# Softmax attention: the last one or two turned tiles of both heads go through one PSUM bank and one copy

## The chip, the cores and the metric

The kernel runs on one core of a Trainium2 chip. The metric is the time of one execution in microseconds (us) as the device gives it; a median of several runs is compared. The core has a matrix engine (PE, with its weight loads shown apart as PEld), a vector engine (DVE), a scalar engine (ACT), GpSimd (POOL) and a sync engine (SP), each with an instruction queue of its own that is worked off in order. They wait for each other by semaphores.

## What is computed

Six layers work on x of 2 x 1024 tokens with 128 channels. The change touches the fifth alone, a causal softmax attention with 16 heads of 64 channels behind a layer norm:

```python
qkv = jnp.einsum('bsm,qhdm->bqhsd', x, W_qkv)
qk_rot = qk * cos + _rotate_half(qk) * sin       # first 32 of the 64 channels of q and k
scores = jnp.einsum('bhqd,bhkd->bhqk', Q, K)
scores = jnp.where(causal, -jnp.inf, scores) / sqrt(DK)
attn = jax.nn.softmax(scores, axis=-1)
out = jnp.einsum('bhqk,bhkd->bhqd', attn, V)
return jnp.einsum('bsh,dh->bsd', out, W_o)
...
x = x + _L1_attn_ref(_layernorm(x, axis=-1), L1_attn_W_qkv, L1_attn_W_o)
```

## The kernel before

`softmax_attention_phase` works on two heads at a time: 8 pairs of heads, the middle ones in a hardware loop (`pairs`). A pair has 16 steps, 8 for each of the two batches; a step is one tile i of 128 query rows, of both heads. Within a batch (a phase, below) `ORDER` takes i as 7, 0, 6, 1, 5, 2, 4, 3, so that a large step (i of 4 or more) and a small one alternate. Row tile i has i+1 key tiles. I call the steps of a phase 0 to 7, and "head A" and "head B" the two heads of the pair.

The work of one step is spread over later ones. In step n, PE computes the scores of step n (`scores`, lines 1275 and 1280), multiplies the turned probabilities of step n-3 with v (`times_v`, L1314), turns head A of step n-2 (`turn(..., 0)`, L1296), does one other job (a projection with rope, L1244; of v, L1251; or an output projection "mix", L1323) and then turns head B of step n-2 (`turn(..., 1)`). DVE takes the row maxima of step n (L1477 for a large step, one for each head; L1482 for both heads of a small one), the inverse of the sums of step n-1 (L1486), copies odd quads (L1373), copies the product out (L1491) and in small steps does its part of the jobs (rope, L1460 and L1461; adding a mix, L1451). ACT takes the exponentials of step n (L1397), copies even quads (L1378), and scales head A of step n-1 (L1389); POOL scales head B (L1204) and does the rest of rope.

A quad is up to four 128x128 tiles of one head that PE turns into one of two PSUM banks (`turned[:, z % 2]`, z the number of the quad). One instruction then copies it to `probT`. Even z are copied by ACT, odd z by DVE. PE may write quad z when quad z-2, which had the same bank, is copied (`copied[z % 2]`). Before the change a phase has 24 quads, for steps 0 to 7: 4, 2, 4, 2, 4, 2, 4, 2. A row of five tiles (i = 4, step 6) has a quad of four and one of a single tile, for each head.

Where ACT copies is written out by hand: in a large step the first even quad lies between the exponentials of head A and head B, the second behind head B's; in a small step the even quads come behind both. DVE copies the first odd quad behind the row maxima and the inverse, then `copy_head`, then the second odd quad, and in a small step a job behind that.

Of the kernel before, what the change touches and what calls it, by code (L numbers as in the profile page):

```python
# [13 lines left out]
P = 128  # L14
# [990 lines left out]
def softmax_attention_phase(nc, s, d, tag):  # L1005
# [6 lines left out]
    N = len(STEPS)  # L1012
    PHASE = N // B
    NPROB, NTURNED = 4, 2
    TURN_LAG, PV_LAG = 2, 3

    QUADS, quad = [], 0
    for b, i in STEPS:
        parts = [(head, lo, min(lo + 4, i + 1)) for head in range(2) for lo in range(0, i + 1, 4)]
        QUADS.append([(quad + z, *part) for z, part in enumerate(parts)])  # L1020
        quad += len(parts)
    NQ = quad
# [5 lines left out]
    with ExitStack() as ctx:  # L1028
        def sem(name):
            return nc.alloc_semaphore(name=f"{tag}_{name}")  # L1030

        def sb(name, shape, dt=F32):
            return ctx.enter_context(nc.sbuf_tensor(f"{tag}_{name}", shape, dt))

        def ps(name, shape):
            return ctx.enter_context(nc.psum_tensor(f"{tag}_{name}", shape, F32))
# [9 lines left out]
        prob = sb("prob", [P, NPROB, 2, T])  # L1046
        probT = sb("probT", [P, NTURNED, 2, T])
# [3 lines left out]
        turned = ps("turned", [P, 2, 512])  # L1051
# [10 lines left out]
        inverse_done, scaled = sem("inverse_done"), [sem("first_scaled"), sem("second_scaled")]  # L1062
        turned_done, copied, pv_done = sem("turned_done"), [sem("even_copied"), sem("odd_copied")], sem("pv_done")
# [15 lines left out]
        def jobs_before(p, n):  # L1079
            return p * N + (NV - 2 + n) if not (isinstance(p, int) and p == 0 and n < PHASE) else NV + n  # L1080
# [147 lines left out]
        def _(pe):  # L1228
# [57 lines left out]
            def turn(p, n, of_head):  # L1286
                if isinstance(p, int) and p == 0 and n == 0:
                    pe.wait_ge(xT_done, NC)
                for z, head, lo, hi in QUADS[n]:
                    if head != of_head:  # L1290
                        continue
                    if lo == 0:
                        pe.wait_ge(scaled[head], p * N + (n + 1))
                    pe.wait_ge(copied[z % 2], p * (NQ // 2) + (z // 2 + COPIED0))
                    for kb in range(lo, hi):
                        mm = pe.transpose(turned[:, z % 2, P * (kb - lo):P * (kb - lo) + P],  # L1296
                                          prob[:, n % NPROB, head, P * kb:P * kb + P], s.ident[:, :])
                    mm.then_inc(turned_done, 1)

            def times_v(p, n):  # L1300
                b, i = STEPS[n]
                if n % PHASE == 0:
                    if b:
                        pe.wait_ge(projection_copied, jobs_before(p, NJ - 1) + 1)
                    elif isinstance(p, int) and p == 0:
                        pe.wait_ge(projection_copied, NV)
                    else:
                        pe.wait_ge(projection_copied, p * N + (NV - 2 - N + PHASE + NJ))
                pe.wait_ge(head_copied, p * N + (n + HEAD0))
                for z, head, lo, hi in QUADS[n][-2:]:  # L1310
                    pe.wait_ge(copied[z % 2], p * (NQ // 2) + (z // 2 + 1 + COPIED0))
                for kb in range(i + 1):
                    for head in range(2):
                        mm = pe.matmul(out[OWN[head], :], v[:, TB * b + kb, OWN[head]],  # L1314
                                       probT[:, n % NTURNED, head, P * kb:P * kb + P], start=(kb == 0), stop=(kb == i))
                mm.then_inc(pv_done, 1)
# [24 lines left out]
            def steps(p, before):  # L1341
                for n in iterations(p):
                    if p is not None:
                        scores(p, n)
                    if isinstance(p, int) and p == 0 and n == 0:
                        project(0, 0, "v", 1, 1, 0)
                        turn_input(2)
                        turn_input(3)
                    pair, m = lagging(p, before, n, PV_LAG)
                    if m is not None:  # L1350
                        times_v(pair, m)
                    turns, m_turn = lagging(p, before, n, TURN_LAG)
                    if m_turn is not None:
                        turn(turns, m_turn, 0)
                    if p is not None and has_job(p, n):
                        kind, number, phase = job_at(n)
                        if kind == "mix":
                            mix(*mixes(p, before, n), number, before_job(p, n))
                        else:
                            project(half_of(p, n), 1 - phase, kind, number, before_job(p, n), p + phase)  # L1360
                    if m_turn is not None:
                        turn(turns, m_turn, 1)
                if p is None:
                    for g in range(2):
                        mix(before, 1, g, LAST_JOBS + g)
# [1 line left out]
            pairs(pe, steps)  # L1367

        def copy_quad(eng, copy, p, n, quads):
            for z, head, lo, hi in quads:  # L1370
                eng.wait_ge(turned_done, p * NQ + (z + 1 + TURNED0))
                eng.wait_ge(pv_done, p * N + (n - NTURNED + 1 + PV0))
                copy(probT[:, n % NTURNED, head, P * lo:P * hi], turned[:, z % 2, 0:P * (hi - lo)]).then_inc(copied[z % 2], 1)  # L1373

        @block.scalar
        def _(act):
# [39 lines left out]
            def steps(p, before):  # L1416
                for n in iterations(p):
                    turns, m_turn = lagging(p, before, n, TURN_LAG)
                    evens = [z for z in QUADS[m_turn] if z[0] % 2 == 0] if m_turn is not None else []
                    done, last = lagging(p, before, n, 1)  # L1420
                    opening = isinstance(p, int) and p == 0 and n == 0
                    if p is not None:
                        exp(p, n, 0)
                        if not large(n):
                            exp(p, n, 1)
                    if opening:
                        round_input(2)
                    if large(n):
                        copy_quad(act, copy, turns, m_turn, evens[:1])
                    if p is not None and large(n):  # L1430
                        exp(p, n, 1)
                    if opening:
                        keep_input(2)
                        round_input(3)
                        keep_input(3)
                    copy_quad(act, copy, turns, m_turn, evens[1:] if large(n) else evens)
                    if last is not None:
                        scale(done, last)
                    if p is not None and has_job(p, n) and job_at(n)[0] == "v":
                        _, g, phase = job_at(n)  # L1440
                        copy_v(half_of(p, n), 1 - phase, g)
# [675 lines left out]
def program(nc, d, out):  # L2117
    with ExitStack() as ctx:
        def sb(name, shape, dt=F32):
# [36 lines left out]
        steps = [lambda g: ternary_ffn_phase(nc, s, g), lambda g: decay_attention_phase(nc, s, d, g),  # L2156
                 lambda g: ternary_ffn_phase(nc, s, g), lambda g: expert_ffn_phase(nc, s, d, g, 0),
                 lambda g: softmax_attention_phase(nc, s, d, g), lambda g: expert_ffn_phase(nc, s, d, g, 1)]
        used_up = nc.snapshot_sems()
        for n, step in enumerate(steps[:STAGES]):  # L2160
# [35 lines left out]
```

## Time and profile before

| | |
|---|---|
| median of 3 runs | 1429.05 us (1425.07 to 1429.61) |
| the profiled execution's own time | 1433.79 us |
| its span in the trace | 1432.0 us |
| PE, DVE, ACT, POOL busy, share of the span | 88%, 71%, 59%, 42% |
| softmax attention, about | 570 us to 1190 us of the span |
| one phase of it (one batch of one pair; there are 16) | 38.45 us |

The start of the exponentials of step 0 comes back every 38.3 to 38.6 us from 612 us on, so one phase can stand for all. The rows below are mainly those of the phase whose step 0 begins at 801.50 us; the next one begins at 839.98 us. Start and duration of a row are from one execution. The end of a matmul is modelled, and matmuls overlap, so the time between two starts says more than a duration.

### The profile page before, as it was taken

The numbers are of one execution on the slowest core, as the hardware profiler recorded it, in microseconds if no ns is written. First come the engines' busy times: TensorE is split into PE (matmuls) and PEld (weight loads), VectorE is DVE, ScalarE is ACT, GpSimd is POOL, SyncE is SP. The second block draws the span as 40 slices with busy tenths as digits, with TensorE's granted clock in tenths as the row PEclk, the third lists the DMA queues.
The fourth block names the chain that finished last, engine by engine and source line by source line (L and its number), as shares of the span: only waits on it lengthen the run. The fifth ranks groups of instructions, "written<-read, shape, count | busy, mean of one in ns | idle before, by whom it ended". The sixth has DMA issues, their size and how long they took to land. (4 is left out here: it accounts for less than half of the span.)

```text
span 1432.0 us, 28072 instructions
## 1 busy us (share of the span) xinstructions
PE 1258.7 (88%) x9088; PEld 917.8 (64%) x9088; DVE 1015.2 (71%) x2104; ACT 849.2 (59%) x1644; POOL 603.9 (42%) x614
## 2 busy tenths in 40 slices
PE   3877689697999997899999999999999986999998
PEld 2722556485777774566666666766676665677776
DVE  4737568568699998566666666666666655599997
ACT  2435254255687783666656666666666664588775
POOL 1336433133344433555545454545455523134441
PEclk9968689798899998999999999999999998799999
DMA  4000000000233320000000000000000000133332
GB/s 159 1 0 0 0 2 2 1 1 8 107 114 113 117 96 23 7 1 7 4 4 4 4 4 0 7 0 7 0 7 0 2 3 1 78 111 110 110 110 66
DMA packets 18487, 49.88 MB, mean 35 GB/s; under 512 B 2514, under 2 KB 9042, under 8 KB 14418
## 3 DMA queue, kind: packets, MB, share of 16 engines
q1 hardware_dynamic: 18420, 49.01, 9.9%
q8 instruction: 39, 0.64, 0.2%
q14 instruction: 28, 0.23, 0.1%
HBM read 47.67 MB, written 1.33 MB: 34 GB/s over the span
## 5 line engine op out<-in xcount | busy, mean ns | idle before, releaser
L1397 ACT ACTIVATE layer_prob<-layer_score,layer_neg_max 128x1024 f32<-128x1024 f32 (+7 forms) x256 | 188.9, 742 | 208.2 <-DVE layer_neg_max L1477 147.3
L1204 POOL TENSOR_TENSOR layer_prob<-layer_prob,layer_inverse 128x1024 f32<-128x1024 f32 (+7 forms) x128 | 147.0, 1148 | 302.4 <-DVE layer_inverse L1486 302.4
L1373 DVE COPY layer_probT<-layer_turned 128x384 f32<-128x384 f32 (+1 forms) x192 | 93.0, 484 | 171.9 <-PE layer_turned L1296 171.9
L1901 ACT ACTIVATE layer_h<-layer_up,raw 128x512 f32<-128x512 f32 x272 | 185.1, 683 | 49.9 <-PE layer_up L1787 40.0
L1296 PE MATMUL layer_turned<-ident,layer_prob 128*128 128x128 f32 x1152 | 177.2, 282 | 34.8 <-ACT layer_probT L1378 31.7
L1931 DVE TENSOR_TENSOR layer_gated<-layer_h,layer_gate 128x512 f32<-128x512 f32 x210 | 175.4, 845 | 17.0 <-DMA layer_gate<-layer_gate_rows 8.0
L1296 PEld LDWEIGHTS layer_turned<-ident,layer_prob 128*128 128x128 f32 x1152 | 125.6, 141 | 78.2 <-ACT layer_probT L1378 38.7
L1941 DVE TENSOR_TENSOR layer_h_lo<-layer_gated,layer_h_hi 128x512 fp32r<-128x512 f32 x210 | 168.8, 805 | 0.0
L1275 PE MATMUL layer_score<-layer_k,layer_q 64*128 64x512 f32 (+3 forms) x768 | 161.7, 526 | 3.7 <-DVE layer_q L1531 2.8
L1314 PE MATMUL layer_out<-layer_probT,layer_v 128*64 128x128 f32 x2304 | 154.0, 278 | 9.6 <-ACT layer_probT L1378 5.2
L1879 ACT ACTIVATE layer_h_hi<-layer_gated 128x512 fp32r<-128x512 f32 x210 | 131.6, 628 | 45.2 <-DVE layer_gated L1931 43.7
L1477 DVE TENSOR_REDUCE layer_neg_max<-layer_score 128x1 f32<-128x1024 f32 (+3 forms) x128 | 124.6, 1016 | 28.9 <-PE layer_score L1280 28.9
L1314 PEld LDWEIGHTS layer_out<-layer_probT,layer_v 128*64 128x64 f32 x2304 | 123.7, 136 | 21.6 <-issue 6.5
L1785 PE MATMUL layer_up<-layer_n_hi,layer_w_hi 128*128 128x512 f32 x272 | 123.5, 454 | 1.8 <-ACT layer_gatesT L1863 0.7
L1727 POOL TENSOR_TENSOR layer_w_hi<-raw,layer_zeros 128x256 fp32r<-128x256 f32 x68 | 66.9, 984 | 120.6 <-DMA raw<-in_experts 120.6
L1378 ACT ACTIVATE layer_probT<-layer_turned 128x512 f32<-128x512 f32 (+1 forms) x192 | 104.1, 542 | 22.4 <-PE layer_turned L1296 22.3
L1787 PE MATMUL layer_up<-layer_n_hi,layer_w_lo 128*128 128x512 f32 x272 | 109.5, 403 | 0.0
L1786 PE MATMUL layer_up<-layer_n_lo,layer_w_hi 128*128 128x512 f32 x272 | 109.5, 402 | 0.0
L1275 PEld LDWEIGHTS layer_score<-layer_k,layer_q 64*128 64x128 f32 x768 | 64.5, 188 | 58.9 <-issue 50.5
L1389 ACT ACTIVATE layer_prob<-layer_prob,layer_inverse 128x1024 f32<-128x1024 f32 (+7 forms) x128 | 99.5, 777 | 0.0
L1808 PE MATMUL layer_acc<-layer_h_hi,layer_w_hi 128*128 128x512 f32 x238 | 98.2, 412 | 1.5 <-DVE layer_h_lo L1941 0.6
L1810 PE MATMUL layer_acc<-layer_h_hi,layer_w_lo 128*128 128x512 f32 x238 | 94.9, 399 | 0.0
(267 smaller groups left out, 2485.0 us busy)
## 6 DMA issues: line engine op xcount, KB each, us to landing
layer_gate<-layer_gate_rows SPq DMA_DIRECT2D x30, 1024.0 KB, 4.6
raw<-in_experts SPq DMA_DIRECT2D x34, 257.0 KB, 2.7
rope<-in_rope SPq DMA_DIRECT2D x1, 2048.0 KB, 8.1
layer_w_in<-in_attn_in SPq DMA_DIRECT2D x8, 128.0 KB, 2.0
out<-x SPq DMA_DIRECT2D x1, 1024.0 KB, 5.1
layer_w_in<-in_attn_in SPq DMA_DIRECT2D x8, 64.0 KB, 1.8
layer_w_out<-in_attn_out SPq DMA_DIRECT2D x8, 64.0 KB, 1.7
maa_w<-in_maa_w SPq DMA_DIRECT2D x1, 320.0 KB, 7.8
```

Of the source, the lines that this page charges most:

```text
L1204: pool.tensor_tensor(row, row, inverse[:, n, 1:2].to_broadcast([P, P * (STEPS[n][1] + 1)]), ALU.mult).then_inc(scaled[1], 1)
L1275: pe.matmul(score[:, base + at:base + upto], q[OWN[head], b, P * i:P * i + P], k[OWN[head], b, at:upto], start=True, stop=(upto < cols), s ...
L1296: mm = pe.transpose(turned[:, z % 2, P * (kb - lo):P * (kb - lo) + P], prob[:, n % NPROB, head, P * kb:P * kb + P], s.ident[:, :])
L1314: mm = pe.matmul(out[OWN[head], :], v[:, TB * b + kb, OWN[head]], probT[:, n % NTURNED, head, P * kb:P * kb + P], start=(kb == 0), stop=(k ...
L1397: act.activation(prob[:, n % NPROB, head, 0:P * (i + 1)], score[:, at:at + P * (i + 1)], ACT.Exp, bias=neg_max[:, n, head:head + 1], accum ...
L1477: dve.tensor_reduce(neg_max[:, n, head:head + 1], score[:, at:at + cols], AX_X, ALU.max, negate=True)\
L1785: pe.matmul(slot, w_hi[:, parity, cols], n_hi[:, k, :], start=True, stop=False)
L1786: pe.matmul(slot, w_hi[:, parity, cols], n_lo[:, k, :], start=False, stop=False)
L1879: act.activation(h_hi[:, u, :], (h if shared(e) else gated)[:, u % RING, :], ACT.Copy).then_inc(hi_done, 1)
L1901: act.activation(h[:, u % RING, :], up[:, u % RING, :], ACT.Gelu, bias=raw[:, parity, u % 2:u % 2 + 1])\
L1931: dve.tensor_tensor(to, h[:, u % RING, :], gate[:, parity, 512 * (u // 2):512 * (u // 2) + 512], ALU.mult)\
L1941: dve.tensor_tensor(h_lo[:, u, :], (h if shared(e) else gated)[:, u % RING, :], h_hi[:, u, :].bitcast(F32), ALU.subtract).then_inc(lo_done, 1)
```

## The change

The rest of a row that does not fill a quad, when it is one or two tiles, is no longer turned for each head in a quad of its own. Both heads' rests go into one quad (two or four tiles), behind all full quads of the step. This quad is turned in PE's `turn(..., 1)`, behind the job, and waits for the scaling of both heads. One copy with two runs of columns takes it to `probT`. A rest of three tiles is treated as before, as are the copy's conditions and the order of everything else.

Quads of steps 0 to 7 then: 4, 1, 4, 1, 3, 2, 3, 2, in all 20 in a phase. Since the parity of z decides who copies, the engines swap some quads. Copies of each turned row, in tiles (A, B: one head; AB: shared):

| turned row | before: ACT | before: DVE | after: ACT | after: DVE |
|---|---|---|---|---|
| 0 (8 tiles) | A4, B4 | A4, B4 | A4, B4 | A4, B4 |
| 1 (1 tile) | A1 | B1 | AB2 | |
| 2 (7 tiles) | A4, B4 | A3, B3 | A3, B3 | A4, B4 |
| 3 (2 tiles) | A2 | B2 | | AB4 |
| 4 (6 tiles) | A4, B4 | A2, B2 | A4, AB4 | B4 |
| 5 (3 tiles) | A3 | B3 | B3 | A3 |
| 6 (5 tiles) | A4, B4 | A1, B1 | B4 | A4, AB2 |
| 7 (4 tiles) | A4 | B4 | A4 | B4 |

```diff
     QUADS, quad = [], 0
     for b, i in STEPS:
-        parts = [(head, lo, min(lo + 4, i + 1)) for head in range(2) for lo in range(0, i + 1, 4)]
+        left = (i + 1) % 4 if (i + 1) % 4 < 3 else 0
+        full = i + 1 - left
+        parts = [((head,), lo, min(lo + 4, full)) for head in range(2) for lo in range(0, full, 4)]
+        if left:
+            parts.append(((0, 1), full, i + 1))
         QUADS.append([(quad + z, *part) for z, part in enumerate(parts)])
...
-                for z, head, lo, hi in QUADS[n]:
-                    if head != of_head:
+                waited = []
+                for z, heads, lo, hi in QUADS[n]:
+                    if heads[-1] != of_head:
                         continue
-                    if lo == 0:
-                        pe.wait_ge(scaled[head], p * N + (n + 1))
+                    for head in heads:
+                        if head not in waited:
+                            pe.wait_ge(scaled[head], p * N + (n + 1))
+                            waited.append(head)
                     pe.wait_ge(copied[z % 2], p * (NQ // 2) + (z // 2 + COPIED0))
-                    for kb in range(lo, hi):
-                        mm = pe.transpose(turned[:, z % 2, P * (kb - lo):P * (kb - lo) + P],
-                                          prob[:, n % NPROB, head, P * kb:P * kb + P], s.ident[:, :])
+                    for part, head in enumerate(heads):
+                        for kb in range(lo, hi):
+                            at = P * (part * (hi - lo) + kb - lo)
+                            mm = pe.transpose(turned[:, z % 2, at:at + P], prob[:, n % NPROB, head, P * kb:P * kb + P], s.ident[:, :])
                     mm.then_inc(turned_done, 1)
...
-            for z, head, lo, hi in quads:
+            for z, heads, lo, hi in quads:
                 eng.wait_ge(turned_done, p * NQ + (z + 1 + TURNED0))
                 eng.wait_ge(pv_done, p * N + (n - NTURNED + 1 + PV0))
-                copy(probT[:, n % NTURNED, head, P * lo:P * hi], turned[:, z % 2, 0:P * (hi - lo)]).then_inc(copied[z % 2], 1)
+                cols = P * (hi - lo)
+                if len(heads) == 1:
+                    to, turned_at = probT[:, n % NTURNED, heads[0], P * lo:P * hi], turned[:, z % 2, 0:cols]
+                else:
+                    to = probT[:, n % NTURNED, :, P * lo:P * hi]
+                    turned_at = turned[:, z % 2, 0:2 * cols].rearrange("p (h c) -> p h c", h=2)
+                copy(to, turned_at).then_inc(copied[z % 2], 1)
```

## Rows read from the trace of the kernel before

**Rows 1.** The page, busy us (share of the span) xinstructions.

```profile
PE 1258.7 (88%) x9088; PEld 917.8 (64%) x9088; DVE 1015.2 (71%) x2104; ACT 849.2 (59%) x1644; POOL 603.9 (42%) x614
```

**Rows 2.** Busy time by engine in 600 us of softmax attention, last the granted clock.

```profile
586.00:1186.00 600.00, 555.79 (x5298) 410.23 (x5296) 379.67 (x831) 377.18 (x847) 299.46 (x256) 1.00 0.01 4
```

**Rows 3.** PE's waits in these 600 us: us in total, times, longest.

```profile
PE layer_turned L1296 <- ACT layer_probT L1378: 31.1, 47, 1.6
PE layer_out L1314 <- ACT layer_probT L1378: 4.6, 15, 0.3
```

**Rows 4.** Timeline of PE, steps 0 and 1: start us, us, instruction, idle before.

```profile
804.83 0.48 PE L1244 MATMUL layer_projected<-layer_x_hi,layer_w_hi 128*128 128x512 f32 x1
...
805.37 0.40 PE L1244 MATMUL layer_projected<-layer_x_hi,layer_w_lo 128*128 128x512 f32 x1
806.69 0.77 PE L1296 MATMUL layer_turned<-ident,layer_prob 128*128 128x128 f32 x5 [0.92 <-ACT layer_probT L1378]
807.39 0.49 PE L1275 MATMUL layer_score<-layer_k,layer_q 64*128 64x128 f32 x4
...
808.27 1.31 PE L1314 MATMUL layer_out<-layer_probT,layer_v 128*64 128x128 f32 x20 [0.31 <-ACT layer_probT L1378]
...
809.93 0.47 PE L1244 MATMUL layer_projected<-layer_x_hi,layer_w_hi 128*128 128x512 f32 x1
```

**Rows 5.** Timeline of DVE, steps 0 and 1.

```profile
803.60 2.36 DVE L1477 TENSOR_REDUCE layer_neg_max<-layer_score 128x1 f32<-128x1024 f32 x2 [0.64 <-PE layer_score L1280]
...
805.94 0.27 DVE L1373 COPY layer_probT<-layer_turned 128x128 f32<-128x128 f32 x1
...
808.10 0.42 DVE L1482 TENSOR_REDUCE layer_neg_max<-layer_score 128x2 f32<-128x256 f32 x1 [0.31 <-PE layer_score L1280]
...
809.11 0.74 DVE L1461 STREAM_SHUFFLE layer_by_sin<-layer_projected 128x512 f32<-128x512 f32 x1
```

**Rows 6.** Timeline of ACT, step 0: its copy between the exponentials.

```profile
806.05 0.59 ACT L1378 ACTIVATE layer_probT<-layer_turned 128x512 f32<-128x512 f32 x1
```

**Rows 7.** Copies by size, 573 to 1150 us: busy us, mean ns | idle before.

```profile
L1373 DVE COPY layer_probT<-layer_turned 128x512 f32<-128x512 f32 x44 | 30.1, 685 | 36.6 <-PE layer_turned L1296 36.6
L1373 DVE COPY layer_probT<-layer_turned 128x256 f32<-128x256 f32 x45 | 18.8, 417 | 47.4 <-PE layer_turned L1296 47.4
L1378 ACT ACTIVATE layer_probT<-layer_turned 128x512 f32<-128x512 f32 x132 | 78.6, 595 | 9.7 <-PE layer_turned L1296 9.6
L1378 ACT ACTIVATE layer_probT<-layer_turned 128x128 f32<-128x128 f32 x15 | 4.2, 278 | 7.2 <-PE layer_turned L1296 7.2
```

**Rows 8.** Timeline of DVE, a copy that PE waits for, step 2.

```profile
817.33 0.69 DVE L1373 COPY layer_probT<-layer_turned 128x512 f32<-128x512 f32 x1 [1.03 <-PE layer_turned L1296]
```

**Rows 9.** Timeline of PE: who waits for that copy, step 3; then steps 4 and 6.

```profile
818.17 1.97 PE L1314 MATMUL layer_out<-layer_probT,layer_v 128*64 128x128 f32 x32 [0.16 <-DVE layer_probT L1373]
...
825.64 0.99 PE L1296 MATMUL layer_turned<-ident,layer_prob 128*128 128x128 f32 x7 [0.61 <-ACT layer_probT L1378]
...
833.31 1.06 PE L1323 MATMUL layer_projected<-layer_w_out,layer_headT 128*128 128x128 f32 x8
834.48 0.87 PE L1296 MATMUL layer_turned<-ident,layer_prob 128*128 128x128 f32 x6
835.28 1.13 PE L1275 MATMUL layer_score<-layer_k,layer_q 64*128 64x512 f32 x4
```

**Rows 10.** Timeline of DVE, steps 3 and 4.

```profile
822.42 0.74 DVE L1461 STREAM_SHUFFLE layer_by_sin<-layer_projected 128x512 f32<-128x512 f32 x1
823.05 1.80 DVE L1477 TENSOR_REDUCE layer_neg_max<-layer_score 128x1 f32<-128x768 f32 x2
...
824.85 0.54 DVE L1373 COPY layer_probT<-layer_turned 128x384 f32<-128x384 f32 x1
```

**Rows 11.** Timeline of ACT: scaling in step 3, the copy in step 6.

```profile
820.60 1.03 ACT L1389 ACTIVATE layer_prob<-layer_prob,layer_inverse 128x896 f32<-128x896 f32 x1
...
833.84 0.59 ACT L1378 ACTIVATE layer_probT<-layer_turned 128x512 f32<-128x512 f32 x1
```

More of the change, by code:

```diff
@@ L1309, in times_v @@
                 pe.wait_ge(head_copied, p * N + (n + HEAD0))
-                for z, head, lo, hi in QUADS[n][-2:]:
+                for z, heads, lo, hi in QUADS[n][-2:]:
                     pe.wait_ge(copied[z % 2], p * (NQ // 2) + (z // 2 + 1 + COPIED0))
```

## The prediction

> **What bounds the kernel now.** I read the page first, for which engine to look at. PE is busy for 88% of the span, DVE for 71, ACT for 59 [rows 1]. The layers differ, so I then cut out softmax attention, the only one that changes. In 600 us of it PE is busy 555.8 us, DVE 379.7 and ACT 377.2, at a granted clock of 1.00, which is the full 2.4 GHz [rows 2]. So PE sets the pace, and the two engines that copy have over a third of their time to spare. A copy that is left out buys nothing by itself: 220 us of spare time on each engine swallow it. It counts where PE waits for a copy. That is the third view, PE's waits: 31.1 us in 47 waits before turning, and 4.6 us before the product with v [rows 3]. Forty-seven waits in 15.6 phases are three in each phase.
>
> The fourth view is the timeline of one phase, engine by engine, since all 16 phases repeat within 0.2 us. The three waits before turning all stand before the turning of head B: of row 6 in step 0 (0.92 us, to 806.69) [rows 4], of row 2 in step 4 (0.61 us, to 825.64) [rows 9], and of row 0 in step 2 (the shortest of the three). A fourth, of row 4 in step 6, is too short for the list (from the modelled end of the mix to 834.48, 0.11 us) [rows 9]. All four have one cause. Head B's first quad needs bank 0, and ACT empties it only behind the exponential of head A, which waits for the row maximum of the scores just made: ACT's copy ends at 806.05 + 0.59 = 806.64, and PE starts at 806.69 [rows 4, 6]. The handover from ACT to PE is thus 0.05 us; from DVE it may be as much as 818.17 - 818.02 = 0.15 us [rows 8, 9].
>
> **The change, step by step.** The 72 turned tiles of a phase stay, and so does PE's own work; a transpose costs about 0.1 us of PE (six take 834.48 to 835.28, five 806.69 to 807.39: the difference is 0.10 to the rounding of the rows, and 0.2 lies around them) [rows 4, 9]. I use 0.11, since 0.80 and 0.70 are each rounded from two starts, and the first tile of a burst costs more than a later one. What moves is which bank, which copy and when. I follow the phase and write each gain as PE's lead on the old time.
>
> Step 0, row 6 (A4, then B4 on ACT, AB2 on DVE). PE turns four tiles of A instead of five, so the rope projection starts 0.11 earlier than 804.83, and PE is through with it at 805.37 + 0.23 - 0.11 = 805.49 (0.23 from start to start, as from the matmul before it) [rows 4]. B4 now has the bank that ACT emptied a step ago, so PE turns it at once: the 0.92 us wait is gone from there. AB2 is next, and it needs the bank of A4, which now DVE copies. DVE's row maxima begin at 803.60, and its first copy stands at 805.94; of 512 columns it takes 0.67 to 0.69 instead of 0.27 and ends at 806.61 [rows 5, 7]. With a handover of 0.05 to 0.15, PE starts AB2 at 806.66 to 806.76, I take 806.71. The wait is not removed, it comes behind other work: five tiles used to follow it, now two. These take 0.70 - 3 x 0.11 = 0.37, so the scores of step 1 start at 807.08 instead of 807.39 [rows 4]. Gain 0.31 (0.26 to 0.36).
>
> Step 1. Behind these scores the product of row 6 waited until 808.27 for ACT's second copy [rows 4]. Now it needs B4 (ACT, done by about 806.7) and AB2 (DVE: turned at about 807.25, copied in 0.42, done at 807.67, with the handover 807.8) [rows 7]. That alone would be a lead of 0.47. But what is late next is the rope projection of step 1. It needs DVE's shuffle of the job before, at 809.11 + 0.74 = 809.85, and PE takes it at 809.93 [rows 4, 5]. This DVE work starts with the row maxima at 808.10, which the scores release, so it moves by the 0.31 of the scores and no more. A lead of 0.31 is left. DVE's new copy ends 0.1 to 0.2 us before these row maxima (at 807.8 now), which is its cover; past that, each 0.1 us costs 0.1 us.
>
> Step 2. Row 0 keeps its four quads and engines, and its wait: everything shifts by 0.31, nothing is won.
>
> Steps 3 and 4. PE turns both tiles of row 1 behind the job instead of one on each side. The job before it waits for DVE's shuffle in any case, so the scores of step 4 come 0.11 later than they would. DVE loses a copy (0.28 us in front of its rope) and takes the maxima when the scores are there instead of behind the shuffle, 823.05 [rows 10]; the two make about 0 (+0.05 to -0.1). In step 4 row 2 has DVE copy A4 and ACT A3. DVE's copy starts at 824.85 and takes 0.67, not 0.54: 825.52, and PE can start B4 at 825.57 to 825.67, against 825.64 now [rows 9, 10]. No gain: one engine's queue replaces the other's, both behind the same row maxima. ACT's copy of row 1 comes about 1 us later, with the scaling of head A of row 2 behind it in its queue, now done at 821.63 [rows 11]. It would end at 822.8, and PE asks for it at about 823.3, 0.5 us later: covered.
>
> Step 5. Four tiles behind the job instead of two and two. One DVE copy of 0.69 instead of 0.42 is done well before PE asks for it in step 6. Nothing.
>
> Step 6, row 4 (A4 and AB4 on ACT, B4 on DVE). PE turns four tiles of A instead of six, starts the mix 0.22 earlier, and B4 needs no wait. AB4 needs ACT's copy, 833.84 + 0.59 = 834.43, at about the moment when PE is through with B4 (834.4 to 834.5), so it starts at 834.48 like the six tiles of before [rows 9, 11]. Four tiles follow instead of six: the scores of step 7 start at 835.28 - 0.22 = 835.06. Gain 0.2. Step 7 (row 5) has one copy on each engine as before and shifts as a whole; PE's wait there is for the add of the job before, which follows the scores.
>
> **Sum.** 0.31 + 0 + 0.2 = 0.5 us a phase, 16 phases: 8 us. Against the profiled execution's 1433.8 us that is 1425.8, a ratio of 0.9944; against the median of 1429.05 us it is **1421 us**.
>
> **Bounds of what the trace doesn't show.** A copy with two runs of columns stands nowhere. Its floor is one run of the same size (0.42 us for 256 columns on DVE), its ceiling two copies of half size (0.15 us more, the fixed part of DVE's rows: 0.417 - 2 x 0.134, where 0.134 is the difference of the sizes by tile) [rows 7]. At the ceiling the cover of step 1 is just used up: 0 to -0.1 us a phase. I take the floor, as 256 columns in one instruction are nearest to it. A phase has four waits for a bank fewer on PE's queue. No row prices a wait that is already met; between 0 and the 0.05 us of a handover each, that is up to 0.2 us a phase, 3 us. I count 0. Of the handovers and step 4 together, 0.15 us a phase either way is open, 2.4 us.
>
> **The rivals.** First, *the copies count in full*: 64 copies fewer at a fixed part of 0.15 us (DVE) to 0.17 (ACT, 0.278 - 0.106) [rows 7] are 10 to 11 us, or the waits of steps 0, 1 and 6 go as a whole: (0.92 + 0.31 + 0.11) x 16 = 21 us [rows 4, 9]. The time would be 1408 to 1418. For it speaks that the page of waits names just these copies; against it that AB2 still waits for a copy that starts at the same 805.94.
>
> Second, *no change*: PE is bound by its work and the remaining waits move. If the scores of step 1 lead by only 0.1, and step 6 by 0.1, 3 us are left: 1426. For it: AB2 needs head A's quad to be emptied and both heads turned, and is released later than B1 alone was. The Trainium skill (Perfetto Trace Analysis, section Optimizing Scalar/DVE Operations) speaks for this rival: grouping into larger operations helps if the engine is saturated, and if it isn't but makes others wait, breaking up may get work done sooner. By that rule this change would gain nothing.
>
> Third, *slower*, by one chain: ACT in steps 3 and 4. Its copy of row 1 now waits for both tiles behind the job, the scaling of row 2 stands behind it, and PE waits for that scaling before it turns row 2. The cover is 0.5 us. From there on, each us costs one on PE, 16 times: for 0.3% slower it must eat the 0.5 us won and 0.3 more, so it must come 1.3 us later than I worked out: 1434. Against it: the pieces are all in the rows, and they leave 0.5 us.
>
> A fourth, that the change does nothing because rests are rare, can be excluded by counting: four of the eight rows have one.
>
> **Chances.** The forecast (gain of 4.3 to 11 us) 0.55; the first rival 0.09; no change, within 0.3%, 0.26; slower 0.10. About 0.3% (4.3 us) is what a measurement of this kernel can tell from no change, as its own runs spread by that much. So faster 0.64, same 0.26, slower 0.10. The forecast's own range is 1418 to 1425. With the other cases the range is 1412 to 1430 us.
>
> **What would show it.** In step 0, PE should turn six tiles in two bursts, with a wait of 0.6 to 0.8 us before the last two, released by DVE's copy (L1373), no longer by ACT. Step 2's wait should stand unchanged, step 4's be about 0.6 and name DVE. The product of step 1 should start about 0.4 to 0.5 us earlier, the rope projection behind it only 0.3. A phase should take 37.95 us instead of 38.45. ACT should lose about 1 us a phase, DVE gain 0.6. Wrong would be a phase over 38.3 or under 37.6 us, a new wait for scaled rows before L1296, or row maxima (L1482) that start behind a copy instead of behind the scores.

## The result and the profile after

| | before | after |
|---|---|---|
| median | 1429.05 us (5 runs, 1425.07 to 1434.53) | 1420.01 us (5 runs, 1419.52 to 1420.76) |
| the profiled execution's own time, span | 1433.79, 1432.0 | 1420.76, 1419.0 |
| softmax attention, from the first scores to the end of the last mix | 629.6 us | 620.7 us |
| one phase | 38.45 us | 37.90 us |

The ratio is 0.9929, 95% interval 0.9909 to 0.9948: 9.0 us faster, where 8 were forecast (1421). The two medians are of whole executions; the stage and the phase are read from one profiled execution of each kernel. The profile answers [rows 1] with this line of its page:

```profile
PE 1253.4 (88%) x9088; PEld 913.7 (64%) x9088; DVE 1032.1 (73%) x2072; ACT 838.3 (59%) x1612; POOL 605.4 (43%) x614
```

DVE and ACT have 32 instructions fewer each. ACT is 10.9 us less busy, DVE 16.9 us more. Of that the copies to `probT` are 17.5 us less on ACT (104.1 to 86.6) and 10.2 more on DVE (93.0 to 103.2), 1.1 and 0.6 us a phase, as forecast; what makes up the rest no view here takes apart. It costs nothing, as PE still sets the pace: in the windows view (us; busy us and instructions of PE, PEld, DVE, ACT, POOL; granted clock, DMA) PE is now busy for 548.6 of 584 us, 93.9%, where it was 92.6% [rows 2].

```profile
586.00:1170.00 584.00, 548.63 (x5222) 406.40 (x5223) 392.51 (x791) 364.00 (x806) 296.51 (x254) 1.00 0.01 4
```

Over the whole stage, from its first scores to its last mix, the same view shows where the time went, before and then after:

```profile
566.36:1195.96 629.60, 576.31 (x5428) 423.73 (x5428) 394.77 (x863) 388.01 (x867) 306.86 (x262) 0.99 0.01 3
```

```profile
567.75:1188.47 620.72, 576.59 (x5428) 425.50 (x5428) 411.77 (x831) 378.54 (x835) 306.51 (x262) 0.99 0.01 3
```

PE does the same work, 576.3 and 576.6 us with 5428 matmuls each. What fell is the time in which it does nothing, from 53.3 to 44.1 us, at the same granted clock (0.99).

PE's waits in 586 to 1170 us, the view of [rows 3]:

```profile
PE layer_turned L1305 <- DVE layer_probT L1387: 17.9, 30, 1.4
PE layer_turned L1305 <- ACT layer_probT L1392: 7.8, 17, 1.1
PE layer_out L1322 <- DVE layer_probT L1387: 2.5, 16, 0.2
```

Two of the three waits a phase before turning now name DVE, and the product's wait for ACT is gone. The waits for copies are 28.2 us in 15.4 phases. Before, they were 38.2 us in 15.6: the two of [rows 3] and this one:

```profile
PE layer_out L1314 <- DVE layer_probT L1373: 2.5, 16, 0.2
```

Timeline of PE after, steps 0 and 1, against [rows 4] (step 0 begins at 799.83 here, at 801.50 there):

```profile
799.83 1.99 PE L1279 MATMUL layer_score<-layer_k,layer_q 64*128 64x512 f32 x8
...
803.83 0.60 PE L1305 MATMUL layer_turned<-ident,layer_prob 128*128 128x128 f32 x4
805.09 0.41 PE L1305 MATMUL layer_turned<-ident,layer_prob 128*128 128x128 f32 x2 [0.66 <-DVE layer_probT L1387]
805.43 0.49 PE L1279 MATMUL layer_score<-layer_k,layer_q 64*128 64x128 f32 x4
...
806.11 1.31 PE L1322 MATMUL layer_out<-layer_probT,layer_v 128*64 128x128 f32 x20
...
807.94 0.50 PE L1248 MATMUL layer_projected<-layer_x_hi,layer_w_hi 128*128 128x512 f32 x1
```

Head B's four tiles follow the job at once, and the shared two wait 0.66 us. The scores of step 1 come 5.60 us after those of step 0 instead of 5.89, the product 6.28 instead of 6.77, the projection 8.11 instead of 8.43. DVE in the same steps, against [rows 5]:

```profile
801.93 2.35 DVE L1491 TENSOR_REDUCE layer_neg_max<-layer_score 128x1 f32<-128x1024 f32 x2 [1.63 <-PE layer_score L1284]
...
804.27 0.67 DVE L1387 COPY layer_probT<-layer_turned 128x512 f32<-128x512 f32 x1
...
805.54 0.42 DVE L1387 COPY layer_probT<-layer_turned 128x256 f32<-128x256 f32 x1 [0.40 <-PE layer_turned L1305]
806.14 0.42 DVE L1496 TENSOR_REDUCE layer_neg_max<-layer_score 128x2 f32<-128x256 f32 x1 [0.18 <-PE layer_score L1284]
...
807.15 0.73 DVE L1475 STREAM_SHUFFLE layer_by_sin<-layer_projected 128x512 f32<-128x512 f32 x1
```

The copy of the shared quad (two runs of columns) takes 0.42 us and ends 0.18 us of idle time before the next row maxima. The shuffle ends at 807.88 and PE's projection starts at 807.94: this is the chain that keeps the product's larger lead from counting.

In step 6 PE turns head B's four tiles and the shared four as one burst:

```profile
832.01 1.07 PE L1305 MATMUL layer_turned<-ident,layer_prob 128*128 128x128 f32 x8
833.01 1.13 PE L1279 MATMUL layer_score<-layer_k,layer_q 64*128 64x512 f32 x4
```

The copy that frees the shared quad's bank ends at 832.37, before PE is through with the first four:

```profile
831.78 0.59 ACT L1392 ACTIVATE layer_probT<-layer_turned 128x512 f32<-128x512 f32 x1
```

**What the change did not do.** The profiled spans differ by 13.0 us, the softmax stages by 8.9. What is ahead of the stage took 1.4 us more, and the last layer, whose code is the same, 5.5 us less. A stretch of 74 us of it, from 10 us behind the stage on, before, then after, in the windows view:

```profile
1206.00:1230.00 24.00, 23.39 (x94) 18.39 (x94) 17.06 (x86) 17.68 (x28) 6.25 (x11) 0.75 0.04 12
1230.00:1280.00 50.00, 47.73 (x179) 34.73 (x179) 37.95 (x56) 33.83 (x57) 14.29 (x18) 0.90 0.28 104
```

```profile
1198.50:1222.50 24.00, 21.20 (x102) 15.85 (x102) 19.47 (x91) 18.30 (x30) 7.38 (x12) 0.93 0.05 13
1222.50:1272.50 50.00, 49.03 (x199) 36.37 (x200) 40.78 (x56) 37.47 (x65) 18.25 (x20) 1.00 0.31 109
```

Behind a stretch in which PE does little (3.14 us busy in the 10 us before, in both), the clock was granted at 0.75 and 0.90 of full speed in the one execution and at 0.93 and 1.00 in the other: 273 matmuls against 301 in the same 74 us. So I compare the stage below, beside the whole time.

### The profile page after: what moved, and what is told of

It is laid out like the page before. It is cut to its first block and busy times, and to the rows that moved or that the text cites. A ratio compares the mean times of both kernels' runs of the same rounds, so it can differ in the third digit from the quotient of the medians.

```text
span 1419.0 us, 27884 instructions
## 1 busy us (share of the span) xinstructions
PE 1253.4 (88%) x9088; PEld 913.7 (64%) x9088; DVE 1032.1 (73%) x2072; ACT 838.3 (59%) x1612; POOL 605.4 (43%) x614
## 5 line engine op out<-in xcount | busy, mean ns | idle before, releaser
L1305 PE MATMUL layer_turned<-ident,layer_prob 128*128 128x128 f32 x1152 | 172.1, 279 | 27.5 <-DVE layer_probT L1387 18.3
L1387 DVE COPY layer_probT<-layer_turned 128x512 f32<-128x512 f32 (+2 forms) x160 | 103.2, 645 | 106.0 <-PE layer_turned L1305 106.0
L1392 ACT ACTIVATE layer_probT<-layer_turned 128x512 f32<-128x512 f32 (+2 forms) x160 | 86.6, 542 | 51.4 <-PE layer_turned L1305 50.4
L1824 PE MATMUL layer_acc<-layer_h_hi,layer_w_lo 128*128 128x512 f32 x238 | 93.9, 394 | 0.0
```

The costliest lines, as they stand in the source:

```text
L1305: mm = pe.transpose(turned[:, z % 2, at:at + P], prob[:, n % NPROB, head, P * kb:P * kb + P], s.ident[:, :])
```

## The experiments

Each run was timed beside the kernel before on the same chip, in three groups on three chips. The kernel before took 1433.73 us beside large_only, small_only, two_copies and dve_between, 1432.67 beside dve_between_row2, act_first, dve_between_job and both_early_job, and 1429.74 beside job_only and before_act_first. So compare times in us inside a group, and ratios or stages across groups. Outside the softmax stage, where all twelve kernels have the same code, their profiled executions took 793.1 to 802.4 us: a ratio can be off by some tenths of a per cent for reasons that lie outside the change, and the stage is the sharper measure. The step times are read from PE's timeline, from the start of the scores of a step to those of the next, in the seventh phase of 16; the stage is as in the table above.

| kernel | ratio (95%) | steps 0 to 7, us | phase | stage |
|---|---|---|---|---|
| before | 1 | 5.89 3.84 5.99 3.99 5.35 4.09 4.63 4.70 | 38.49 | 629.6 |
| the change | 0.9929 (0.9909 to 0.9948) | 5.60 3.83 5.99 4.09 5.19 4.13 4.34 4.70 | 37.88 | 620.7 |
| large_only | 0.9901 (0.9883 to 0.9919) | 5.60 3.84 5.99 4.00 5.34 4.09 4.42 4.70 | 37.98 | 620.9 |
| small_only | 0.9973 (0.9961 to 0.9985) | 5.89 3.85 5.99 4.09 5.19 4.13 4.56 4.70 | 38.41 | 629.2 |
| two_copies | 0.9905 (0.9887 to 0.9923) | 5.61 3.85 5.99 4.10 5.19 4.13 4.34 4.70 | 37.91 | 620.8 |
| dve_between | 0.9881 (0.9861 to 0.9900) | 4.77 4.87 6.00 4.10 4.65 4.21 4.34 4.70 | 37.64 | 615.2 |
| dve_between_row2 | 0.9854 (0.9833 to 0.9875) | 5.60 3.85 5.99 4.10 4.65 4.20 4.34 4.70 | 37.44 | 613.6 |
| act_first | 0.9857 (0.9838 to 0.9877) | 5.61 3.84 5.52 4.11 5.19 4.13 4.30 4.70 | 37.41 | 613.3 |
| job_only | 0.9925 (0.9909 to 0.9941) | 5.61 3.77 5.99 4.02 5.19 4.13 4.34 4.64 | 37.69 | 618.0 |
| dve_between_job | 0.9808 (0.9789 to 0.9827) | 4.78 4.34 5.99 4.04 4.65 4.21 4.34 4.64 | 37.00 | 606.3 |
| both_early_job | 0.9755 (0.9740 to 0.9771) | 4.78 4.34 5.52 4.11 4.65 4.21 4.31 4.64 | 36.56 | 599.5 |
| before_act_first | 0.9856 (0.9832 to 0.9880) | 5.34 4.55 5.51 4.06 4.70 4.09 4.31 4.70 | 37.26 | 610.1 |

In some kernels phases of two kinds take turns, and the seventh is the longer one. Step 4 takes 5.35 and 5.25 us where row 2's quads are as before (before, large_only). With DVE's early copy in step 0, steps 0 and 1 take 4.77 and 4.88 or 4.74 and 4.80. In before_act_first, step 0 takes 5.34 or 5.25 and step 4 4.70 or 4.62.

### Sharing in the large rows alone, in the small rows alone

```diff
-        left = (i + 1) % 4 if (i + 1) % 4 < 3 else 0
+        left = (i + 1) % 4 if (i + 1) % 4 < 3 and i >= 4 else 0
```

> Rests are shared in the large rows alone (6 and 5 tiles), so 32 of the 64 copies go. My theory, that the time comes from the two stalls of PE on ACT's copy in steps 0 and 6: both stay gone. Step 0 takes 5.60 us instead of 5.89 and step 6 4.34 instead of 4.63, the rest as in the kernel before, so a phase is 38.45 - 0.58 = 37.87 us and the time 1419 to 1421 us, as with the whole change. If the copies as such count (fewer fixed parts on ACT and DVE), half the gain is left: about 1424.5 us.

1419.85 us, and a stage of 620.9 us: the whole gain of the stage, with half of the saved copies. Step 0 came as expected; step 6 is 4.42, not 4.34. The ratio is 0.9901, 13.9 us, of which the stage accounts for 8.7.

```diff
-        left = (i + 1) % 4 if (i + 1) % 4 < 3 else 0
+        left = (i + 1) % 4 if (i + 1) % 4 < 3 and i < 4 else 0
```

> Rests are shared in the small rows alone (1 and 2 tiles), the other 32 copies. My theory: steps 0 and 6 keep 5.89 and 4.63 us. Step 3 gets 0.1 us longer (both tiles of row 1 are turned behind the job), step 4 up to 0.15 shorter (row 2's quads change engines): a phase of 38.35 to 38.5 us, a time within 0.2% of the kernel before, 1426 to 1430. If the copies as such count, half the gain is there: about 1424.5 us.

1429.84 us beside 1433.73 of the kernel before. The stage lost 0.4 us, as my theory had it; the other half of the copies is worth next to nothing. The whole time is 0.27% shorter, clear of the noise (0.9961 to 0.9985), and the stage accounts for a tenth of that. The rest, 3.5 us, lies outside the stage, as about 5 us do for large_only and two_copies. The clock at the start of the last layer differs between executions; whether it does so systematically between programs stays open.

Step 6 was a surprise in both: 0.21 with the large rows, 0.07 with the small ones, 0.29 with both. In large_only, PE's timeline and then ACT's have it:

```profile
830.09 1.14 PE L1305 MATMUL layer_turned<-ident,layer_prob 128*128 128x128 f32 x8
831.16 1.13 PE L1279 MATMUL layer_score<-layer_k,layer_q 64*128 64x512 f32 x4
```

```profile
829.94 0.59 ACT L1392 ACTIVATE layer_probT<-layer_turned 128x512 f32<-128x512 f32 x1
```

The eight tiles take 1.07 us from start to start here, and in the profile after only 1.00 (832.01 to 833.01): ACT's copy ends at 830.53, when PE has just got through head B's four, so I take it that the shared four still lose 0.07 there. In the profile after, ACT starts its exponential 0.86 us after the row maxima start, here 0.94, and the copy is there in time. In small_only it is 0.86 too (832.73 to 833.59), which fits its 0.07. In both kernels ACT has no copy in step 5, as the shared quad of row 3 is DVE's; why the exponential then starts 0.08 us sooner no run shows.

### One quad, two copies

```diff
-                copy(to, turned_at).then_inc(copied[z % 2], 1)
+                if len(heads) == 2:
+                    copy(to[:, 0, :], turned_at[:, 0, :])
+                    copy(to[:, 1, :], turned_at[:, 1, :]).then_inc(copied[z % 2], 1)
+                else:
+                    copy(to, turned_at).then_inc(copied[z % 2], 1)
```

> The change with the shared quad turned as one, but copied by two instructions, one for each head, of which the second hands the bank back: the number of copies is again that of the kernel before (384), banks, engines and PE's order are those of the change. My theory: nearly nothing is lost, 0 to 0.1 us a phase in step 1 (DVE's second instruction eats the cover ahead of the row maxima) and 0 elsewhere: 1420 to 1422 us. If the smaller number of copies is what counts, the time goes back to about 1429 us.

1420.34 us, a stage of 620.8 us, and every step as in the change to 0.02 us. This is the run that settles it: with 384 copies, as many as before, the whole gain is there, so it doesn't come from copies saved. What it comes from is read from the timeline: the order in which PE fills the two banks lets head B's four tiles go at once and leaves two tiles behind the wait instead of five. The sharing, the order and the swap of the copying engines come together in all of these kernels; no run changes one of them alone.

### DVE's copy between the row maxima

The change, with DVE's loop of row maxima in large steps altered (`between`: head A's first quad is DVE's):

```diff
+                    between = p is not None and large(n) and odds[:1] and odds[0][1:3] == ((0,), 0)
                     if p is not None:
                         for heads in ((0,), (1,)) if large(n) else ((0, 1),):
                             row_max(p, n, heads)
+                            if between and heads == (0,):
+                                copy_quad(dve, dve.tensor_copy, turns, m_turn, odds[:1])
...
-                    copy_quad(dve, dve.tensor_copy, turns, m_turn, odds[:1])
+                    if not between:
+                        copy_quad(dve, dve.tensor_copy, turns, m_turn, odds[:1])
```

> The change, and in a large step DVE copies its first quad between the row maxima of the two heads instead of behind both, where that quad is the first of head A (rows 6 and 2, turned in steps 0 and 4). My theory, that PE's remaining wait there is only the place of the copy in DVE's queue: step 4 gets 0.4 to 0.55 us shorter (5.19 to about 4.7), while step 0 with step 1 gains 0 to 0.3, since the rope projection of step 1 then waits for a chain through the exponential of head B. Time 1408 to 1413 us. The rival, that the maxima of head B, 0.6 us later, hold ACT and then PE up by as much: 1418 to 1424 us.

1417.85 us, outside the 1408 to 1413 of my theory and just under its rival's 1418; large_only took 1419.85 on the same chip. The stage is 5.5 us shorter than with the change. Step 4 gave 0.54, as expected, and step 5 took 0.08 back. But step 0 gave 0.83 and step 1 took 1.04 back (0.86 and 0.96 in the other kind of phase): together a loss of 0.1 to 0.2 us, where I had a gain of 0 to 0.3. Timeline of PE, then of DVE, in step 1:

```profile
803.25 1.31 PE L1322 MATMUL layer_out<-layer_probT,layer_v 128*64 128x128 f32 x20 [0.81 <-DVE layer_probT L1387]
...
805.42 0.50 PE L1248 MATMUL layer_projected<-layer_x_hi,layer_w_hi 128*128 128x512 f32 x1 [0.27 <-DVE layer_by_sin L1475]
```

```profile
802.69 0.41 DVE L1387 COPY layer_probT<-layer_turned 128x256 f32<-128x256 f32 x1
803.02 0.42 DVE L1496 TENSOR_REDUCE layer_neg_max<-layer_score 128x2 f32<-128x256 f32 x1
803.79 0.17 DVE L1500 RECIPROCAL layer_inverse<-layer_total 128x2 f32<-128x2 f32 x1 [0.35 <-ACT layer_prob L1411]
804.02 0.69 DVE L1474 TENSOR_TENSOR layer_by_cos<-layer_projected,rope 128x512 f32<-128x512 f32 x1
```

Two new waits stand in place of the one removed. The product waits 0.81 us for the shared quad, whose copy now stands behind head B's maxima; the projection waits for DVE's rope, which stands behind the inverse, which waits 0.35 us for ACT's exponential of head B. That exponential comes later because DVE's copy now stands ahead of head B's maxima, so the rival's mechanism is at work here. In step 4 it costs little: 0.54 less 0.08 stayed. Further runs take this apart. For row 2 alone (`STEPS[m_turn][1] == 6` as the condition):

> As the run before (DVE's first quad copied between the row maxima of head A and head B), but for row 2 alone, that is in step 4; step 0 stays as in the change. The last run showed step 4 at 4.65 us instead of 5.19, step 5 at 4.21 instead of 4.13, but step 1 at 4.8 to 4.9 instead of 3.84, which ate step 0's 0.83. My theory: each step keeps its own effect, a phase takes 37.90 - 0.54 + 0.08 = 37.44 us, the softmax stage 7 us less than with the change, time 1411 to 1414 us. The rival, that the phases' chains are linked and step 0 or 1 gets longer in turn: 1416 to 1420 us.

1413.63 us, a phase of 37.44 us, as expected: each step keeps its own effect. And with both rows and this edit:

```diff
-                    if last is not None:
-                        invert(done, last)
                     if p is not None and not large(n):
                         take_job(p, before, n - 1)
+                    if last is not None:
+                        invert(done, last)
```

> DVE's first quad between the maxima for rows 6 and 2, as in the run of that name, and in a small step DVE does the job of the step before (its part of rope) ahead of the inverse. In that run the inverse of step 1 waited 0.35 us for ACT's exponential of head B, and the rope behind it held PE's projection up. My theory, that this chain is what ate step 0's gain: step 1 falls from 4.8 to about 4.35, a phase to 37.1 us, time 1405 to 1409 us. The rival, that the product in step 1, which waits for the shared quad's copy behind the maxima of head B, eats it alone: 1411 to 1414 us.

1405.94 us, a phase of 37.00 (36.90 in the other kind). Step 1 falls to 4.34, as expected. The rope's late start was 0.53 us of the loss; the product's wait for the shared quad, still 0.80 us, is what remains. The edit alone, on the change:

> The change, with DVE's part of the last job ahead of the inverse in small steps, and nothing else. My theory: this order matters only once the chain through the exponential of head B is late, as in the runs with an early copy in step 0. Here the inverse waits for nothing, so it costs the rope 0.07 us: each phase may gain 0.05 to 0.1 us in steps 1, 3 and 7, a time of 1418 to 1421 us. The rival, that the order alone gave part of the last two runs' gain: 1410 to 1415 us.

1418.29 us, 0.2 us a phase (0.07, 0.07 and 0.06 in steps 1, 3 and 7). Of the 0.64 us by which dve_between_job's phase is shorter than dve_between's, then, about 0.44 belong to the chain that the early copy had made late.

### ACT's copy ahead of the exponential

```diff
+                    ahead = p is not None and large(n) and evens[:1] and evens[0][1:3] == ((0,), 0)
+                    if ahead:
+                        copy_quad(act, copy, turns, m_turn, evens[:1])
                     if p is not None:
                         exp(p, n, 0)
...
-                    if large(n):
+                    if large(n) and not ahead:
                         copy_quad(act, copy, turns, m_turn, evens[:1])
```

> The change, and in a large step ACT copies its first quad ahead of the exponential of head A, where that quad is head A's first (rows 0 and 4, in steps 2 and 6). My theory: PE's wait of 0.36 us in step 2 goes (0.5 us counted from start to start), but the exponentials come up to 0.7 us later and with them ACT's copy for the product in step 3, which then waits: 0.15 to 0.3 us a phase are left, 1415 to 1418 us. In step 6 nothing changes, PE did not wait there. The rival, that the later exponentials cost as much as the wait: 1419 to 1422 us.

1412.9 us, a larger gain than I had expected. Step 2 gave 0.47, step 6 0.04, and step 3 took no more than 0.02 back. Timeline of PE, then of ACT:

```profile
805.13 1.15 PE L1305 MATMUL layer_turned<-ident,layer_prob 128*128 128x128 f32 x8
...
807.31 1.42 PE L1322 MATMUL layer_out<-layer_probT,layer_v 128*64 128x128 f32 x22 [0.32 <-ACT layer_probT L1392]
...
809.21 0.50 PE L1248 MATMUL layer_projected<-layer_x_hi,layer_w_hi 128*128 128x512 f32 x1
```

```profile
804.19 0.60 ACT L1392 ACTIVATE layer_probT<-layer_turned 128x512 f32<-128x512 f32 x1 [3.10 <-PE layer_turned L1305]
804.69 1.00 ACT L1411 ACTIVATE layer_prob<-layer_score,layer_neg_max 128x896 f32<-128x896 f32 x1
...
806.65 0.60 ACT L1392 ACTIVATE layer_probT<-layer_turned 128x512 f32<-128x512 f32 x1
```

The product's wait is there, 0.32 us, and it is just covered. The projection behind the product needs DVE's shuffle as well, which follows the scores of step 3 and so keeps the lead:

```profile
808.40 0.74 DVE L1478 STREAM_SHUFFLE layer_by_sin<-layer_projected 128x512 f32<-128x512 f32 x1
```

It ends at 809.14, and the projection starts at 809.21, 3.00 us behind the scores (2.99 in the change, 815.25 to 818.24). The product takes PE 1.90 us from start to start (818.17 to 820.07 in the kernel before), so by itself it would have allowed the same 809.21. No cover is left.

### The same edit on the kernel before, and all edits together

The same edit, with `ahead` in every large step, on the kernel before, with nothing shared:

> The kernel before, nothing shared, all 384 copies. Only ACT's first quad of every large step (head A's first, in all four) is copied ahead of the exponential of head A instead of behind it. My theory, that what counts is where the copy stands in ACT's queue, not how many copies there are: PE's waits before head B's tiles go in steps 2, 4 and 6 (5.99 to 5.5, 5.3 to 4.7, 4.63 to 4.4 us); in steps 0 and 1 the later exponential and ACT's second copy behind it give most of it back (5.89 + 3.84 = 9.73 to about 9.6). That is 1.2 to 1.5 us a phase, 1406 to 1411 us against 1429, more than the whole change gave. The rival, that the exponentials, 0.6 us later in every large step, hold up the product and the next row's scaling: 1418 to 1425 us.

1408.92 us beside 1429.74, ratio 0.9856, and a stage 19.5 us shorter: twice the gain of the whole change (8.9 us), with one copy moved up in ACT's queue in each large step. Steps 2, 4 and 6 are 0.48, 0.65 and 0.32 us shorter. Steps 0 and 1 together are 0.16 us longer (9.89 against 9.73, where I had expected 9.6): the exponential and the second copy now come late. PE's timeline there:

```profile
800.80 0.49 PE L1275 MATMUL layer_score<-layer_k,layer_q 64*128 64x128 f32 x4 [0.23 <-ACT layer_prob L1397]
...
802.39 1.31 PE L1314 MATMUL layer_out<-layer_probT,layer_v 128*64 128x128 f32 x20 [1.00 <-ACT layer_probT L1378]
```

> All three together: DVE's first quad between the maxima (rows 6 and 2), ACT's ahead of the exponential (rows 0 and 4), DVE's job ahead of the inverse. My theory, that these are separate waits of PE: the gains add, 36.8 to 37.0 us a phase, 1400 to 1406 us. The rival, that ACT's later exponentials meet the inverse that now stands behind the job: 1407 to 1412 us.

1398.92 us, ratio 0.9755 (0.9740 to 0.9771), the fastest of all, with a phase of 36.56 us (36.46 in the other kind), below the 36.8 to 37.0 that I had expected. The gains add, to 0.03 us: 37.00 of dve_between_job less the 0.47 of act_first is 36.53. What is left of PE's waits in 564 us of it:

```profile
PE layer_out L1322 <- DVE layer_probT L1387: 11.7, 16, 0.8
PE layer_out L1322 <- ACT layer_probT L1392: 6.3, 19, 0.8
```

Before turning next to nothing is left; the largest is now that of the product of row 6, in step 1, 0.8 us in each phase.

## Why the prediction was right

**Step 0, right.** Forecast: B4 at once, the shared pair behind a wait of 0.6 to 0.8 us for DVE, scores earlier by 0.31. Measured: a wait of 0.66 us that names DVE's copy (L1387, the L1373 of before), scores earlier by 0.29. DVE's handover was at the upper end of the bound: 804.27 + 0.67 = 804.94, and PE starts at 805.09.

**Step 1, right.** The product leads by 0.49 (forecast 0.47), the projection by 0.32 (0.31). DVE's shuffle is what it waits for.

**Step 2, right**: unchanged.

**Steps 3 to 5, nearly.** Forecast about 0. Step 3 is 0.10 longer, step 4 0.06 to 0.16 shorter, step 5 0.04 longer, in all 0.02 us gained in every second phase and 0.08 lost in the others. The mechanism was right. Timeline of DVE, then of PE, against [rows 9, 10]:

```profile
821.02 1.82 DVE L1491 TENSOR_REDUCE layer_neg_max<-layer_score 128x1 f32<-128x768 f32 x2 [0.42 <-PE layer_score L1284]
...
822.83 0.67 DVE L1387 COPY layer_probT<-layer_turned 128x512 f32<-128x512 f32 x1
```

```profile
823.65 0.96 PE L1305 MATMUL layer_turned<-ident,layer_prob 128*128 128x128 f32 x7 [0.48 <-DVE layer_probT L1387]
```

The maxima start when the scores are there, and the wait of 0.48 us names DVE. The cover of the scaling was as worked out: ACT ends it 0.5 us before PE asks,

```profile
819.73 1.03 ACT L1403 ACTIVATE layer_prob<-layer_prob,layer_inverse 128x896 f32<-128x896 f32 x1
```

```profile
821.29 0.98 PE L1305 MATMUL layer_turned<-ident,layer_prob 128*128 128x128 f32 x7
```

so the slower rival, which needed this chain 1.3 us later, had nothing to stand on.

**Step 6, right in kind, too small.** Forecast 0.2, measured 0.29. large_only shows the 0.21 of the forecast, where the shared quad still just waits for ACT; in the full change it doesn't wait at all. The other 0.08 comes with the sharing of the small rows (0.07 in small_only), which the forecast put at nothing in step 5.

**The sum**: 0.29 in step 0, 0.29 in step 6, less 0.03 for steps 3 to 5, is 0.55 us a phase, where 0.5 was forecast; 8.9 us of stage, where 8 were. Small errors partly cancel in it: 0.02 too much in step 0, 0.03 in steps 3 to 5, 0.09 too little in step 6. That the whole time came out within 1 us of 1421 is in part luck: here the time outside the stage was the same in both medians, but beside large_only and two_copies, with the same stage, the kernel before was 13 to 14 us slower.

**The bounds**: the copy with two runs of columns costs what one run costs (0.42 us on DVE), and two_copies shows that even two instructions would have been covered. The waits that are already met, which I counted at 0 for want of a row, have no run of their own.

**The rivals.** That copies count as such is refuted by small_only (32 copies, 0.4 us) and two_copies (no copy saved, all of the gain). That whole waits go is refuted by the 0.66 us that stands in step 0; the product's wait in step 1 did fall out of the list, but step 1 is no shorter for it. No change didn't come: the scores of step 1 lead by 0.29 and not 0.1. The rule of the Trainium skill (Perfetto Trace Analysis, section Optimizing Scalar/DVE Operations) that I set beside it speaks of grouping operations, and as far as that goes the runs agree: the grouped copy by itself brings nothing (a stage of 620.7 us against 620.8 in two_copies), and neither copying engine is saturated (DVE 73%, ACT 59%). My reading of it, that the change would gain nothing, was wrong: the shared quad also changes which bank is free when.

What I did not see is that a larger gain lay in the same rows. I named the cause of all four waits, a copy behind an exponential, but followed only what the change does about it.

## What to carry to other kernels

Where one engine is busy for over 90% and two others for 65%, count its waits, and not the instructions of the others: half of the saved copies bought next to nothing (0.4 us of stage), the rest only by moving a wait behind four tiles of work. When a wait goes back to the place of an instruction in another engine's queue, try to move that instruction first (19.5 us of stage here, against 8.9 for the sharing). And follow each move to the next chain that the same queue feeds: DVE's early copy in step 0 won 0.83 us and lost 1.04 in the next step; putting the job ahead of an inverse that waits brought half of that back.

## What was not expected of the hardware

From the end of a copy's row to the start of the matmul that waits for it, 0.05 us pass when ACT has copied (806.64 to 806.69), and 0.15 us when DVE has (804.94 to 805.09; 818.02 to 818.17), so a copy releases PE 0.1 us later from DVE. This is not so of all of DVE's instructions: behind its shuffle PE starts after 0.05 to 0.08 us (805.37 to 805.42 in dve_between, 809.85 to 809.93 in the kernel before). And the clock granted at the start of the last layer, behind a stretch with little matmul work, differed between executions (0.75 and 0.93 in its first 24 us of dense matmuls); the last layers of the profiled executions of before and after differ by 5.5 us, more than half of what the change itself gave.
